# The token phase of a transformer block: pairs of 128-row tiles replaced by a pipeline of single tiles

**Trace summary.** How to read it: one execution, slowest core, us unless ns; L and a number is a source line. 1 busy time by engine, 2 the same in 40 slices (tenths; PEclk the granted TensorE clock), 3 DMA queues, 4 the chain that set the end, 5 groups by cost and what they waited for, 6 DMA issues and landing times.

```text
span 5916.7 us, 89211 instructions
## 1 busy us (share of the span) xinstructions
PE 5113.6 (86%) x25133; PEld 2540.5 (43%) x25161; DVE 3822.4 (65%) x6400; ACT 2444.1 (41%) x4698; POOL 3058.0 (52%) x909
## 2 busy tenths in 40 slices
PE   6999999985599999997569999999657999999954
PEld 3444444433344444443334544444334444444422
DVE  4666565658575757575856665657684757575768
ACT  0445454531154545453125454545213545454511
POOL 1555565652165656564226565656323756565622
PEclk8999999987799999998789999999778999999976
DMA  5323223221313141412121323232213141413121
GB/s 120 71 59 72 59 61 67 52 60 50 73 36 86 33 86 33 86 33 67 54 65 36 84 47 72 49 74 46 61 46 78 33 86 33 86 33 86 33 72 43
DMA packets 255591, 358.52 MB, mean 61 GB/s; under 512 B 17009, under 2 KB 104849, under 8 KB 255122
## 3 DMA queue, kind: packets, MB, share of 16 engines
q1 hardware_dynamic: 255122, 352.81, 26.3%
HBM read 212.67 MB, written 33.55 MB: 42 GB/s over the span
## 4 chain that ended last, share of the span: by engine, by line
PE 72%; DVE 11%; DMA 10%; issue 3%; ACT 3%; SPq 1%; POOL 0%; ACTq 0%; DVEq 0%; POOLq 0%
PE ps_m L436 20%; PE ps_s L451 17%; PE ps_o L476 15%; DMA qst<-lo 6%; PE ps_z L456 4%; PE ps_m L422 4%; PE ps_m L403 3%; PE ps_m L411 3%; DMA xk<-in_xT_dram 3%; PE ps_s L501 2%; DVE stats L742 2%; PE ps_m L515 1%; SPq L257 1%; PE ps_s L515 1%; ACT prob L604 1%
## 5 line engine op out<-in xcount | busy, mean ns | idle before, releaser
L706 DVE TENSOR_REDUCE umax<-ps_m 128x1 f32<-128x512 f32 x4160 | 2565.3, 683 | 715.5 <-PE ps_m L436 715.5
L604 ACT ACTIVATE prob<-ps_s 128x512 f32<-128x512 f32 x4096 | 2125.0, 601 | 1650.1 <-PE ps_s L451 1429.2
L900 POOL TENSOR_TENSOR acc<-acc,prob 128x2048 f32<-128x2048 f32 x512 | 2345.9, 4582 | 454.3 <-ACT prob L604 430.5
L451 PE MATMUL ps_s<-qst,kst 99*128 99x512 f32 x4096 | 1694.4, 429 | 129.0 <-ACT prob L604 76.4
L436 PE MATMUL ps_m<-kst,qst 97*128 97x512 f32 x4160 | 1726.4, 423 | 30.6 <-DMA qst<-lo 30.6
L451 PEld LDWEIGHTS ps_s<-qst,kst 99*128 99x128 f32 x4096 | 759.3, 189 | 1206.6 <-ACT prob L604 660.4
L476 PE MATMUL ps_o<-prob,vst 128*32 128x512 f32 x8192 | 1092.0, 605 | 0.0
L436 PEld LDWEIGHTS ps_m<-kst,qst 97*128 97x128 f32 x4160 | 793.3, 191 | 471.5 <-DVE umax L706 331.7
L900 POOL TENSOR_TENSOR acc<-prob 128x2048 f32<-128x2048 f32 x64 | 293.0, 4578 | 741.0 <-ACT prob L604 741.0
L686 DVE SCALAR_TENSOR_TENSOR lo<-ps_m,bias,hi 128x512 fp32r<-128x512 f32 x134 | 100.6, 751 | 777.6 <-ACT hi L583 456.0
L884 POOL TENSOR_TENSOR obuf<-obuf,zinv 128x512 f32<-128x512 f32 x64 | 82.1, 1283 | 911.7 <-DVE zinv L719 911.7
(11 more groups left out here) (106 smaller groups left out, 2534.9 us busy)
## 6 DMA issues: line engine op xcount, KB each, us to landing
xk<-in_xT_dram SPq DMA_DIRECT2D x70, 1024.0 KB, 8.8
xq<-in_xT_dram SPq DMA_DIRECT2D x67, 1024.0 KB, 8.8
kst<-hi SPq DMA_DIRECT2D x136, 256.0 KB, 10.3
qst<-hi SPq DMA_DIRECT2D x132, 256.0 KB, 5.6
kst<-lo SPq DMA_DIRECT2D x68, 256.0 KB, 10.0
wq<-in_wT_dram SPq DMA_DIRECT2D x67, 256.0 KB, 9.4
qst<-lo SPq DMA_DIRECT2D x66, 256.0 KB, 6.8
ctxT_dram<-obuf SPq DMA_DIRECT2D x64, 256.0 KB, 2.6
```

What stands on the lines that cost most here:

```text
L451: nc.tensor.matmul(ps_s[:, (i * HG * NKC + HG * c + h) % NSB, :], kst[i // NQB % 2][0:RALL, h, c * P:(c + 1) * P], qst[i % 2][0:RALL, h, : ...
L604: nc.scalar.activation(prob[:, c % NPB, h, :], ps_s[:, (i * HG * NKC + HG * c + h) % NSB, :], ACT.Exp, scale=SCALE).then_inc(ex, 1)
L706: nc.vector.tensor_reduce(umax[:, m, kb:kb + 1], ps_m[:, u % NMB, :], AX.X, ALU.max).then_inc(mred, 1)
L900: nc.gpsimd.tensor_tensor(acc[:], a, prob[:, c % NPB], ALU.add).then_inc(padd, 1)
```

**Timings so far.**

| what | value |
|---|---|
| time, median of 3 (lowest to highest) | 5915.57 us (5913.42 to 5923.06) |
| the profiled execution: time, span | 5918.79 us, 5916.7 us |
| span busy: PE, DVE, ACT, POOL | 86%, 65%, 41%, 52% |
| token phase of the first batch: first load issued to next score matmul | 1302.42 to 1578.20 us |
| in 1398 to 1429 us (31 us) busy: PE, DVE, ACT, POOL | 16.21, 26.67, 3.84, 8.68 us |
| granted TensorE clock in that stretch | 0.72 of full speed |

**Task.**

```python
attn_out = ctx @ Wo.T + bo
y = x + attn_out
r1 = (y - mean(y)) * rsqrt(var(y) + LN_EPS) * gamma + beta    # first norm
x1 = layernorm(x + r1)                                        # second norm
xh = x1 @ H                                                   # Hadamard, 512 x 512
scale = clip(max(abs(xh), axis=-1), 1e-5) / 7
xq = clip(round(xh / scale), -8, 7) * scale
ffn = einsum('bsi,oi->bso', xq, ternary(weight))
out = layernorm(x1 + ffn)                                     # third norm
```

**Change tried.** The phase becomes a pipeline of single tiles. A step s works on the output projection of tile s+1, the sum and the first statistics of tile s, the first norm of s-1, the second norm, butterflies and Hadamard product of s-2, the quantisation and ternary product of s-3, the residual sum of s-4 and the third norm of s-5; 16 tiles take steps -1 to 20, written out one after the other. The second and third norms and the scaling to integers move to ScalarE as activations with a scale and a bias per row. The butterflies move to GpSimd, which no longer multiplies by gamma (VectorE does, in a fused operation). The clips to -8 and 7 go, since scaled values lie within 7. The square roots and Newton steps of up to three norms, one of each of three tiles, are done in one go per step. Only added lines are shown, those of SyncE, TensorE, ScalarE, VectorE and GpSimd in this order; they replace the bodies of `tokens` above.

```diff
+NT = L // P
+LN1, LN2, LN3 = range(3)
+AGE = {LN1: 1, LN2: 2, LN3: 5}
+STEPS = NT + AGE[LN3]
+NST = 3
...
+        tXB = [rows[:, t, :] for t in range(2)]
+        tXG = [rows[:, 2 + t, :] for t in range(3)]
+        tY = [rows[:, 5 + t, :] for t in range(4)]
+        tB = rows[:, 9, :]
+        tH = [rows[:, 10 + t, :] for t in range(2)]
+        tHT = [rows[:, 12 + t, :] for t in range(2)]
+        tO = [rows[:, r, :] for r in (17, 18, 19)]
+        tQ = rows[:, 20, :]
+        tQB = [rows[:, 21, :].bitcast(BF16)[:, t * D:(t + 1) * D] for t in range(2)]
+        tQT = [rows[:, 22, :].bitcast(BF16)[:, t * D:(t + 1) * D] for t in range(2)]
...
+        ps_wo = [ps_s[:, t, :] for t in range(3)]
+        ps_ht, ps_qt, ps_h = ps_o[:, :], ps_z[:, :], ps_m[:, 0, :]
+        ps_f = [ps_m[:, 1 + t, :] for t in range(2)]
...
+                for s in range(-1, STEPS):
+                    with step_of(sp, b) as bb:
+                        if 0 <= s + 1 < NT - 2:
+                            wait_alone(sp, c_xg, bb * NT + (s + 2), passed)
+                            load_rows(bb, s + 3)
+                            wait_alone(sp, c_wo, bb * NT + (s + 2), passed)
+                            load_context(bb, s + 3)
+                        if 0 <= s - AGE[LN3] < NT:
+                            store(bb, s - AGE[LN3])
+                batch_done(sp, c_st, b, passed)
...
+                for s in range(-1, STEPS):
+                    with step_of(pe, b) as bb:
+                        t = s + 1
+                        if t < NT:
+                            pe.wait_ge(c_ldc[t % 2], bb * (NT // 2 * 16) + (t // 2 + 1) * 16)
+                            if t >= 3:
+                                pe.wait_ge(c_y, bb * NT + (t - 2))
+                            for h in range(NG):
+                                mm = nc.tensor.matmul(ps_wo[t % 3], tC[t % 2][:, h * P:(h + 1) * P], wo_sb[:, h, :],
+                                                      start=h == 0, stop=h == NG - 1)
+                            mm.then_inc(c_wo, 1)
+                        t = s - 3
+                        if 0 <= t < NT:
+                            pe.wait_ge(c_q, bb * NT + (t + 1))
+                            if t >= 1:
+                                pe.wait_ge(c_qtc, bb * NT + t)
                             for c in range(IC):
+                                mm = nc.tensor.transpose(ps_qt.bitcast(BF16)[:, c * P:(c + 1) * P],
+                                                         tQB[t % 2][:, c * P:(c + 1) * P], identb[:])
+                            mm.then_inc(c_qt, 1)
+                            pe.wait_ge(c_qtc, bb * NT + (t + 1))
+                            if t >= 2:
+                                pe.wait_ge(c_fo, bb * NT + (t - 1))
+                            for c in range(IC):
+                                mm = nc.tensor.matmul(ps_f[t % 2], tQT[t % 2][:, c * P:(c + 1) * P], ternT[:, c, :],
+                                                      start=c == 0, stop=c == IC - 1)
+                            mm.then_inc(c_ffn, 1)
+                        t = s - 2
+                        if 0 <= t < NT:
+                            pe.wait_ge(c_w, bb * NT + (t + 1))
+                            if t >= 1:
+                                pe.wait_ge(c_wtc, bb * NT + t)
+                            for c in range(IC):
+                                mm = nc.tensor.transpose(ps_ht[:, c * P:(c + 1) * P], tH[t % 2][:, c * P:(c + 1) * P], ident[:])
                             mm.then_inc(c_wt, 1)
+                            pe.wait_ge(c_wtc, bb * NT + (t + 1))
+                            if t >= 1:
+                                pe.wait_ge(c_q1, bb * NT + t)
                             for c in range(IC):
+                                mm = nc.tensor.matmul(ps_h[:, c * P:(c + 1) * P], tHT[t % 2][:, c * P:(c + 1) * P], hadm[:],
                                                       start=True, stop=True)
                             mm.then_inc(c_h, 1)
...
+                for s in range(STEPS):
+                    with step_of(act, b) as bb:
+                        norms = norms_of(s)
+                        if norms:
+                            cols = slice(norms[0], norms[-1] + 1)
+                            act.wait_ge(c_mv, bb * (3 * NT) + moments_by(s))
+                            nc.scalar.activation(lnv[:, s % 2, cols, 0], mv[:, cols, 1], ACT.Sqrt, bias=eps[:]).then_inc(c_sd, 1)
+                        t = s - AGE[LN2]
+                        if 0 <= t < NT:
+                            act.wait_ge(c_rs, bb * (STEPS - 1) + s)
+                            nc.scalar.activation(tY[t % 4], tY[t % 4], ACT.Identity, scale=lnv[:, s % 2, LN2, 1:2],
+                                                 bias=lnv[:, s % 2, LN2, 4:5]).then_inc(c_x1, 1)
+                        t = s - 3
+                        if 0 <= t < NT:
+                            act.wait_ge(c_sc, bb * NT + (t + 1))
+                            nc.scalar.activation(tQ, ps_h, ACT.Identity, scale=qsc[:, t % 2, 2:3], bias=magic[:]).then_inc(c_q1, 1)
+                            if t >= 2:
+                                act.wait_ge(c_qt, bb * NT + (t - 1))
+                            act.wait_ge(c_q1, bb * NT + (t + 1))
+                            nc.scalar.activation(tQB[t % 2], tQ, ACT.Copy, bias=-MAGIC).then_inc(c_q, 1)
+                            if t >= 2:
+                                act.wait_ge(c_ffn, bb * NT + (t - 1))
+                            act.wait_ge(c_qt, bb * NT + (t + 1))
+                            nc.scalar.activation(tQT[t % 2], ps_qt.bitcast(BF16)[:, 0:D], ACT.Copy).then_inc(c_qtc, 1)
+                        t = s - AGE[LN3]
+                        if 0 <= t < NT:
+                            act.wait_ge(c_rs, bb * (STEPS - 1) + s)
+                            nc.scalar.activation(tO[t % NST], tO[t % NST], ACT.Identity, scale=lnv[:, s % 2, LN3, 1:2],
+                                                 bias=lnv[:, s % 2, LN3, 4:5]).then_inc(c_o, 1)
+                        t = s - 2
+                        if 0 <= t < NT:
+                            if t >= 2:
+                                act.wait_ge(c_h, bb * NT + (t - 1))
+                            act.wait_ge(c_wt, bb * NT + (t + 1))
+                            nc.scalar.activation(tHT[t % 2], ps_ht, ACT.Copy).then_inc(c_wtc, 1)
...
+                        if s < NT:
+                            dve.wait_ge(c_wo, bb * NT + (s + 1))
+                            dve.wait_ge(c_xb, bb * NT + (s + 1))
+                            nc.vector.tensor_tensor(ps_wo[s % 3], ps_wo[s % 3], tXB[s % 2], ALU.add).then_inc(c_sum, 1)
+                        norms = norms_of(s)
+                        if norms:
+                            cols = slice(norms[0], norms[-1] + 1)
+                            mean, var = mv[:, cols, 0], mv[:, cols, 1]
+                            sd, r, a, w, nb = (lnv[:, s % 2, cols, k] for k in range(5))
+                            if 0 <= s - 2 - AGE[LN2] < NT:
+                                dve.wait_ge(c_x1, bb * NT + (s - 1 - AGE[LN2]))
+                            if 0 <= s - 2 - AGE[LN3] < NT:
+                                dve.wait_ge(c_o, bb * NT + (s - 1 - AGE[LN3]))
+                            dve.wait_ge(c_sd, bb * (STEPS - 1) + s)
+                            mark(nc.vector.reciprocal(r, sd))
+                            own()
+                            mark(nc.vector.tensor_tensor(a, r, r, ALU.mult))
+                            own()
+                            mark(nc.vector.scalar_tensor_tensor(out=w, in0=var, scalar=LN_EPS, in1=a, op0=ALU.add, op1=ALU.mult))
+                            own()
+                            mark(nc.vector.tensor_scalar(w, w, -0.5, 1.5, ALU.mult, ALU.add))
+                            own()
+                            mark(nc.vector.tensor_tensor(r, r, w, ALU.mult))
+                            own()
+                            nc.vector.scalar_tensor_tensor(out=nb, in0=mean, scalar=-1.0, in1=r, op0=ALU.mult, op1=ALU.mult)\
+                                .then_inc(c_rs, 1)
+                        q, f, y = s - 3, s - 4, s - 1
+                        if 0 <= q < NT:
+                            dve.wait_ge(c_h, bb * NT + (q + 1))
+                            nc.vector.tensor_reduce(qsc[:, q % 2, 0:1], ps_h, AX.X, ALU.max, apply_absolute_value=True)\
+                                .then_inc(c_mx, 1)
+                        if 0 <= f < NT:
+                            dve.wait_ge(c_ffn, bb * NT + (f + 1))
+                            nc.vector.scalar_tensor_tensor(out=ps_f[f % 2], in0=ps_f[f % 2], scalar=qsc[:, f % 2, 1:2],
+                                                           in1=wscale[:], op0=ALU.mult, op1=ALU.mult).then_inc(c_fs, 1)
+                        if 0 <= q < NT:
+                            dve.wait_ge(c_mx, bb * NT + (q + 1))
```

(119 more changed lines are left out.)

216 lines of the change are left out of this document (24 added, 192 removed).

**Forecast.** Token phase bound by a VectorE-TensorE chain, afterwards by TensorE's order: 31 us filling, fifteen steps 164, draining 18 make 213 against 276 us, saving 63 a batch, 250 in all; predicted 5660 us, range 5590 to 5745.

**Outcome.** The kernel now needs 6.0% less time.

The changed kernel takes 5560.96 us (median of 4 runs, 5557.7 to 5564.91) against 5917.08 us before: a ratio of 0.9398 (95% interval 0.9381 to 0.9414), 356 us less.

What follows compares the result with a forecast made beforehand.

Steps and rivals of the forecast that it cites:

- The mechanism: Token phase: a chain handing pairs of tiles between VectorE and TensorE, 30.9 us a pair, gives way to TensorE's program order.
- the 10.9 us forecast for a pipeline step: Steady pipeline step: TensorE's pieces in program order, with two round trips to ScalarE and semaphores, set 10.9 us.
- a higher clock as a chance: TensorE: more even work could raise its clock from 0.72 and shorten the projection; put into the range only.
- The other terms: Token phase of a batch: filling about 31 us, fifteen steps 164 us, draining with last store about 18; 213 against 276.
- The row maximum: From the Hadamard product over VectorE's maximum and two quantising activations: about 4.2 us, just hidden beside the projection.
- eleven full passes and 9 us a step: VectorE's work per tile: about eleven passes of 0.69 us and some ten tiny ones, 9 us, not setting the step.
- ScalarE and GpSimd, put at under 4 and at 5.5 to 6.5 us: Work per step: ScalarE six passes of 0.6 us, GpSimd two of 1.35 us and four halves; neither sets the step.
- The feared loss: Instruction waits at 22 step boundaries, 4 us each: 88 us a batch lost against 63 gained, about 6015 us; slower 0.06.

**Why the prediction was wrong.**

The mechanism was right. The old order was a chain that handed a pair of tiles between VectorE and TensorE every 30.9 us; the pipeline replaced it with a step of 8.45 us per tile, 16.9 us for two, whose length follows from TensorE's order and its round trips to ScalarE and VectorE. Attention was untouched, and the whole gain came from the token phases (275.8 to 187.0 us, four times 88.8 us). The clock alone would not have done it: with idle products that TensorE computes while it waits, the one pair of the old order that ran at full clock throughout still took 27.1 us (that kernel took 5887.7 us).

**The failed step is the 10.9 us forecast for a pipeline step; it measured 8.45 us.** The forecast added up TensorE's pieces at the durations that they had in the old order: projection 4.56, transposes 1.13, Hadamard product 2.07, together 7.76 us. Those were taken at a granted clock of 0.72, a mixture of the two levels, 1.2 and 2.4 GHz, in an order in which TensorE paused for long in each pair (it was busy for 16.2 of 31 us). In the new order TensorE is granted its full clock in the steady stage, and the same pieces took 3.60, 0.60 and 1.16 us, together 5.36 us. The difference, 2.40 us, taken from 10.9 gives 8.5 us. The trace before had the warning in it: the second projection of the very pair that was read took 3.60 us. The page "TensorE: Matmul & The Clock Gate" of the Trainium skill (section "The HAM clock gate") states that the array runs at one of these two levels by how busy it has been; the trace agrees, with 1.16 us for the Hadamard product at a granted clock of 1.00 and 2.07 to 2.09 us in the drain at 0.55.

**That the clock is the cause of the short step is shown from both sides.** With three quarters of the projection left out, the granted clock fell to 0.57, the step rose to 10.45 us and the kernel became 58 us slower (5618.7 us). With idle projections added where the drain had none, the clock stayed at 1.00, steps of 10.8 and 10.2 us became 8.4 and 7.9 us, and the kernel became 26 us faster (5534.6 us). The forecast named a higher clock as a chance, but used it only for the width of the range, and too little of it.

**The other terms held.** From first load to first Hadamard product 31 us were forecast and 32.8 measured (1298.4 to 1331.2), for draining and the last store 18 and 19.3 (1466.1 to 1485.4). The fifteen steps between were to be 164 us and took 134.9: most at 8.45 us, the first at 9.8, and the last three at 10.8, 10.8 and 10.2 us where the clock fell. The sum was 213 us against 187; four times 26 us is 104 us, and the time was 99 us below the forecast.

**The row maximum was not hidden.** The forecast had the way over VectorE's maximum and the two quantising activations just hidden behind the projection. With the projection at 3.60 us it ended 0.48 us later and set the step. That the difference of 2.40 us alone meets the measured step is therefore partly luck: this wait came on top of the sum, and its other terms, copies, code transposes, ternary product and semaphores, took 2.6 us with their overlaps in place of 3.1. With the two tiny scale operations moved ahead of two full passes on VectorE the step fell to 7.79 us and the kernel to 5518.3 us.

**VectorE was sized too large.** The forecast gave it eleven full passes and 9 us a step; it has nine and is busy for 7.1 us. At 9 us it, and not TensorE, would have kept the step above the 8.45 us measured, whatever the clock. ScalarE and GpSimd, put at under 4 and at 5.5 to 6.5 us, took 4.3 and 5.4 us and set nothing.

**Order and moves pay most together.** The pipeline with norms, scaling and butterflies all on VectorE took 5811.9 us: 105 us of the 356. The old order with the butterflies alone moved to GpSimd took 5924.5 us, 0.15% more than before. Undoing one move of the changed kernel cost 122 us (butterflies) or 75 us (norms), because VectorE stands right behind the chain: 7.1 us busy in a step of 8.45. In the run with the butterflies, operations of VectorE that waited for GpSimd added about 2 us to a step.

**The feared loss did not come.** Waits at the boundaries of the written-out steps were put at 4 us for the strongest way to a slower kernel; VectorE's gap there is 0.18 to 0.19 us in the steady stage.

**What to carry to other kernels.**

A duration of TensorE read at a partial clock belongs to the order it was read in: where a change closes its pauses, look in the same trace for the piece at the other level, add the chain up a second time at full-clock durations, and give that sum its share of the forecast. In a stage too thin to hold the clock, repeating a product that nobody reads can be faster than waiting: with that in the drain, the scale computed right behind the maximum and the two transposes of a step together, the kernel takes 5485.9 us, 0.9276 of the time before. And judge a move between engines by the order around it: the same butterflies were worth nothing in a chain and 122 us in a pipeline.

**What the hardware showed that was not expected.**

Less work on TensorE made each step longer: 10.45 us with a quarter of the projection at a granted clock of 0.57, 8.45 us with all of it at 1.00.

With the butterflies back on VectorE, a VectorE operation on three columns that reads two operands from SBUF took 1.25 us in place of 0.17 while an add of GpSimd ran for 1.26 us, and a butterfly took 1.37 in place of 0.42. The Trainium skill's page "SBUF — State Buffer" (section "Who interferes with whom") states that a VectorE instruction with two SBUF inputs contends with a GpSimd instruction that reads SBUF, over a shared port pair that is an exclusive lock; the trace agrees. It was not always VectorE that lost: a butterfly that began 0.09 us behind another add of GpSimd kept its 0.42 us, and that add took 1.63 us in place of 1.26. VectorE's full passes with one operand in PSUM show no such stall: in the changed kernel its sum into PSUM took 0.70 us while an add of GpSimd was running.
